# A macaron block of experts, scan attention and experts: the product kv kept in its PSUM bank

## The chip, the cores and the metric

The kernel runs on one core of a Trainium2 chip. The metric is the time of one execution on the device in microseconds, as the median of several runs. The engines are named as in the profile: PE (TensorE matmul) and PEld (its weight load), DVE (VectorE), ACT (ScalarE), POOL (GpSimd), SP (SyncE, which issues DMAs).

## The reference

The input has 8 units of 512 tokens with 128 features. Each unit goes through three stages, each on the layer norm of its input and each added back to it: a feed-forward stage with 16 gated experts (top 2) and a shared one, an attention stage, and the feed-forward stage again. The attention stage, to which the change belongs, is cut to its core here:

```python
Q = (X @ Wq.T).reshape(B, L, H, d)            # H = 16 heads, d = 8
K = (X @ Wk.T).reshape(B, L, H, d)
V = (X @ Wv.T).reshape(B, L, H, d)
KV = jnp.einsum('blhd,blhe->blhde', K, V)
KVc = jnp.cumsum(KV, axis=1)                  # running sum over the tokens
Y = jnp.einsum('blhd,blhde->blhe', Q, KVc)
Y = jnp.einsum('hed,blhd->blhe', Bm, Y)       # Bm from the lower triangle of Ltri
return Y.reshape(B, L, D) @ Wc.T
```

## The kernel before

**Layout.** Features lie on the 128 partitions and the 512 tokens of a unit on the free axis, so a tile is 128x512 and fills one PSUM bank in f32. All eight banks have an owner: `pg` (gate), `pc` (expert weights), `py` (down), `pv` (values), `pa` (attention output), `pt` (turned tiles and small products), `pu0` and `pu1` (up).

**Attention.** For each of the eight value channels e of a head there is one step on each of four engines. PE multiplies the split values `vhl` by a 0/1 matrix `rep` into `pv` (L953), so that each partition (head, k) sees the value e of its head. DVE multiplies that by the keys `kT` and writes `kv`, a tile in SBUF with two buffers (L768), then runs the sum over the tokens as a `tensor_tensor_scan` from `kv` and a broadcast `ones` into one of four buffers `cum` (L772). POOL multiplies `cum` by the queries `qT` into `prod` (L465). PE multiplies `prod` by the matrices `mix` in f32 and accumulates over e in `pa` (L962). These steps are called v0 to v7 on PE and DVE, p0 to p7 on POOL, b0 to b7 on PE. The semaphore `s_kv` counts products, `s_cum` scans. The next L953 waits on `s_kv`: it may overwrite `pv` as soon as the product has been taken from it.

**Feed-forward.** A stage has 11 blocks of hidden columns. For a block PE runs `gate` (three matmuls), `spread` (one, in the first nine blocks), `up` (three) and, two blocks later, `down` (three, L982 to L984). ACT makes `sg` from `pg` (L573), `cs` from `pc` (L576) and the high half `hh` of `h` (L585); POOL makes `sc` = `sg` x `cs` (L482); DVE makes `h` from `pu` and `sc` (L790) and the low half `hl` from `h` and `hh` (L781).

**Order.** Every engine runs through the same hand-written list of slots. An iteration has 22, one for each block of the two feed-forward stages (the first stage of unit i in slots 0 to 10, the second stage of unit i-1 in slots 11 to 21), and in each slot `front`, `main`, `middle`, `rest`, `behind` and `end` follow each other. The tables `FRONT`, `MIDDLE`, `BEHIND` put the attention steps into slots: v0 to v3 stand in slots 18 to 21, v4 and v5 in slots 0 and 1 of the next iteration, v6, b4 and v7 together in slot 2, and b5, b6, b7 in slot 3. Within a slot PE runs gate, spread, up, then v, b, then `down` of two blocks before. DVE runs `hl` of two blocks before, `h` of one block before, then `kv` and scan. POOL runs p and `sc`. Around the attention of the first and the last unit the slots hold no feed-forward block. The lines that the change touches are the allocation of `kv`, L768 and L772 in `values` on DVE, and the two waits in `values` and `spread_value` on PE.

Of the kernel before, what the change touches and what calls it, by code (L numbers as in the profile page):

```python
# [37 lines left out]
P = 128  # L38
UNITS, TOK = 8, 512
# [10 lines left out]
HEADS, HD = 16, 8  # L50
# [5 lines left out]
AT_BUFS = 4  # L56
# [149 lines left out]
def macaron(nc, x, wg, wu, wd, rw, wq, wk, wv, wc, lt, const, out):  # L206
    ctx = ExitStack()
    with ctx:
        def sb(name, shape, dt=F32):
            return ctx.enter_context(nc.sbuf_tensor(name, shape, dt))  # L210

        def pb(name):
            return ctx.enter_context(nc.psum_tensor(name, [P, TOK], F32))

        def sem(name):
            return ctx.enter_context(nc.semaphore(name))
# [22 lines left out]
        ones, unused = sb("ones", [P, 1]), sb("unused", [P, 1])  # L239
# [29 lines left out]
        kT, qT = sb("kT", [P, TOK]), sb("qT", [P, TOK])  # L269

        vhl = sb("vhl", [P, 2, TOK], F32R)
        kv = sb("kv", [P, 2, TOK])
        cum, prod = (sb(n, [P, AT_BUFS, TOK]) for n in ("cum", "prod"))


        pg, pc, py, pv, pa, pt = (pb(n) for n in ("pg", "pc", "py", "pv", "pa", "pt"))
# [36 lines left out]
        s_v, s_kv, s_cum, s_pr, s_o = (sem(n) for n in (  # L313
            "v_ready", "kv_done", "cum_done", "prod_done", "attn_out"))
# [336 lines left out]
        def _(dve):  # L651
# [110 lines left out]
            def values(e):  # L762
                def f(u, i, steady):

                    if e == 0:
                        dve.wait_ge(s_k, u + 1)
                    dve.wait_ge(s_v, u * HD + e + 1)
                    nc.vector.tensor_tensor(kv[:, e % 2], pv[:], kT[:], ALU.mult).then_inc(s_kv, 1)  # L768
                    dve.wait_ge(s_kv, u * HD + e + 1)
                    if steady or u > 0 or e >= AT_BUFS:  # L770
                        dve.wait_ge(s_pr, u * HD + e - AT_BUFS + 1)
                    nc.vector.tensor_tensor_scan(cum[:, e % AT_BUFS], ones[:].to_broadcast([P, TOK]), kv[:, e % 2],  # L772
                                                 0.0, ALU.mult, ALU.add).then_inc(s_cum, 1)
                return f

# [79 lines left out]
        def _(pe):  # L855
            def three(dst, wh, wl, h, l):

                nc.tensor.matmul(dst, wh, h, start=True, stop=False)  # L858
                nc.tensor.matmul(dst, wh, l, start=False, stop=False)  # L859
                return nc.tensor.matmul(dst, wl, h, start=False, stop=True)  # L860
# [72 lines left out]
            def values(u, i, steady):  # L933

                pe.wait_ge(s_xl["at"], u + 1)
                if not steady and u == 0:
                    pe.wait_ge(s_wlo["wv"], 1)
                    pe.wait_ge(s_mix, 2)
                else:
                    pe.wait_ge(s_kv, u * HD)  # L940
                w_h, w_l = (w[:].rearrange("p g n -> p (g n)") for w in (wv_h, wv_l))
                three(pv[:], w_h, w_l, xh["at"][:], xl["at"][:]).then_inc(s_vp, 1)

            def spread_value(e):
                def f(u, i, steady):

                    if e == 0:
                        if not steady and u == 0:
                            pe.wait_ge(s_rep, 1)
                        pe.wait_ge(s_vl, 2 * u + 2)  # L950
                    else:
                        pe.wait_ge(s_kv, u * HD + e)
                    nc.tensor.matmul(pv[:], rep[:, e % HALF_E, :], vhl[:, e // HALF_E], start=True,  # L953
                                     stop=True).then_inc(s_v, 1)
                return f
# [162 lines left out]
```

## Time and profile before

| | us |
|---|---|
| median of 3 runs | 682.05 (680.91 to 683.65) |
| the profiled execution | 686.72 |
| its span, first to last instruction | 684.9 |
| busy: PE / DVE / POOL / ACT | 590.3 / 577.1 / 375.9 / 348.5 |

The profile comes from one execution, and durations and start times below are its own. A row of the timeline gives the start, the time taken, the engine, the line, the operation, what it writes and reads, and in brackets how long the engine had been idle before and who ended that. Rows of PE overlap, since matmuls are pipelined: the distance between starts is what one costs. A DVE row too can start a little before the one in front of it has ended.

### The profile page before, as it was taken

Reading aid. Unit: us, or ns where it says so; the run is one execution under the profiler, and the core shown is the slowest. Engines: PE = TensorE matmul, PEld = TensorE weight load, DVE = VectorE, ACT = ScalarE, POOL = GpSimd, SP = SyncE. Lnnn points to the kernel's source line nnn. Section 1 sums busy time; section 2 is a strip of 40 time slices with the busy share of each in tenths; the row PEclk is TensorE's granted clock in tenths of the full one; section 3 lists DMA queues with packets and bytes.
Section 4 is the critical chain, followed back from the end, with each engine's and each line's share of the span. In section 5 each row is a group of like instructions: output and inputs, shape, how many; then the busy total and the mean of one; then the engine's idle time right before and its main releaser. Section 6 shows DMA issues by size and latency. Waiting matters only on the chain.

```text
span 684.9 us, 8990 instructions
## 1 busy us (share of the span) xinstructions
PE 590.3 (86%) x2394; PEld 418.1 (61%) x2394; DVE 577.1 (84%) x1160; ACT 348.5 (51%) x649; POOL 375.9 (55%) x305
## 2 busy tenths in 40 slices
PE   2799778998989879988999879988899888976896
PEld 1576316765667657865677656765577656732674
DVE  4686887799889998899889998899889987886774
ACT  2666303664457435664467435754466434620473
POOL 5454253557745766556645766556645754624453
PEclk9999876999999999999999999999999999988998
DMA  6000000000000000000000000000000000000000
GB/s 212 15 2 0 17 0 0 1 16 1 15 1 2 16 16 0 1 16 0 15 0 0 15 15 0 0 15 0 15 0 0 1 16 2 0 1 0 0 17 15
DMA packets 11325, 7.90 MB, mean 12 GB/s; under 512 B 704, under 2 KB 10912, under 8 KB 11296
## 3 DMA queue, kind: packets, MB, share of 16 engines
q1 hardware_dynamic: 10864, 6.79, 3.2%
q10 hardware_dynamic: 432, 0.78, 0.3%
q8 instruction: 12, 0.20, 0.1%
q14 instruction: 17, 0.14, 0.1%
HBM read 5.47 MB, written 2.10 MB: 11 GB/s over the span
## 4 chain that ended last, share of the span: by engine, by line
DVE 31%; PE 24%; issue 20%; POOL 14%; ACT 5%; POOLq 1%; DVEq 0%; ACTq 0%
POOL sc L482 8%; DVE cum L772 6%; DVE hl L781 6%; DVE h L790 5%; DVE kv L768 3%; POOL prod L465 3%; PE py L982 3%; DVE xn_f L676 3%; DVE xn_at L676 2%; PE pg L858 2%; PE pg L859 2%; PE pg L860 2%; PE py L984 2%; PE py L983 2%; PE pt L885 2%
## 5 line engine op out<-in xcount | busy, mean ns | idle before, releaser
L482 POOL TENSOR_TENSOR sc<-sg,cs 128x512 f32<-128x512 f32 x128 | 170.9, 1336 | 132.7 <-ACT cs L576 122.2
L781 DVE TENSOR_TENSOR hl<-h,hh 128x512 fp32r<-128x512 f32 (+1 forms) x176 | 147.9, 840 | 32.1 <-ACT hh L585 31.5
L585 ACT ACTIVATE hh<-h 128x512 fp32r<-128x512 f32 (+1 forms) x176 | 111.0, 631 | 121.2 <-DVE h L790 120.3
L573 ACT ACTIVATE sg<-pg 128x512 f32<-128x512 f32 (+1 forms) x176 | 104.8, 595 | 93.7 <-PE pg L860 92.6
L465 POOL TENSOR_TENSOR prod<-cum,qT 128x512 f32<-128x512 f32 x64 | 96.3, 1505 | 90.7 <-DVE cum L772 77.8
L790 DVE TENSOR_TENSOR h<-pu,sc 128x512 f32<-128x512 f32 (+1 forms) x176 | 119.6, 679 | 8.1 <-POOL sc L482 8.0
L772 DVE TENSOR_TENSOR_SCAN cum<-ones,kv 128x512 f32<-128x512 f32 x64 | 119.5, 1867 | 4.7
L982 PE MATMUL py<-hh,wd_h 128*128 128x512 f32 (+1 forms) x176 | 86.3, 490 | 23.9 <-DVE hl L781 23.9
L482 POOL TENSOR_TENSOR sc<-sg,cs_shared 128x512 f32<-128x512 f32 (+1 forms) x48 | 66.0, 1376 | 59.4 <-ACT sg L573 35.8
L962 PE MATMUL pa<-prod,mix 128*128 128x512 f32 x128 | 72.0, 654 | 15.9 <-POOL prod L465 15.9
L576 ACT ACTIVATE cs<-pc 128x512 f32<-128x512 f32 x128 | 75.9, 593 | 0.6 <-PE pc L1007 0.6
L982 PEld LDWEIGHTS py<-hh,wd_h 128*128 128x128 f32 (+1 forms) x176 | 33.5, 190 | 63.5 <-DVE hl L781 58.7
L984 PE MATMUL py<-hh,wd_l 128*128 128x512 f32 (+1 forms) x176 | 70.4, 400 | 0.0
L983 PE MATMUL py<-hl,wd_h 128*128 128x512 f32 (+1 forms) x176 | 70.4, 400 | 0.0
L858 PE MATMUL pg<-xh_f,wg_h 128*128 128x512 f32 (+1 forms) x165 | 67.0, 406 | 0.1
L858 PE MATMUL pu<-xh_f,wu_h 128*128 128x512 f32 (+1 forms) x165 | 66.3, 402 | 0.0
L859 PE MATMUL pg<-xl_f,wg_h 128*128 128x512 f32 (+1 forms) x165 | 66.0, 400 | 0.0
L859 PE MATMUL pu<-xl_f,wu_h 128*128 128x512 f32 (+1 forms) x165 | 65.9, 399 | 0.0
L860 PE MATMUL pg<-xh_f,wg_l 128*128 128x512 f32 (+1 forms) x165 | 65.8, 399 | 0.0
L860 PE MATMUL pu<-xh_f,wu_l 128*128 128x512 f32 (+1 forms) x165 | 65.7, 398 | 0.0
L1007 PE MATMUL pc<-cT_f,sel 128*128 128x512 f32 x135 | 54.4, 403 | 0.0
L962 PEld LDWEIGHTS pa<-prod,mix 128*128 128x128 f32 x128 | 23.5, 199 | 35.0 <-POOL prod L465 31.3
(146 smaller groups left out, 918.1 us busy)
## 6 DMA issues: line engine op xcount, KB each, us to landing
x_next<-in_x SPq DMA_DIRECT2D x8, 256.0 KB, 2.8
out<-x_out SPq DMA_DIRECT2D x8, 256.0 KB, 2.3
cst<-in_const SPq DMA_DIRECT2D x1, 896.0 KB, 8.3
wg_s<-in_wg SPq DMA_DIRECT2D x1, 688.0 KB, 4.7
wu_s<-in_wu ACTq DMA_DIRECT2D x1, 688.0 KB, 8.2
wd_s<-in_wd SPq DMA_DIRECT2D x1, 640.0 KB, 9.6
cst<-in_const ACTq DMA_DIRECT2D x1, 64.0 KB, 2.6
wq_s<-in_wq SPq DMA_DIRECT2D x1, 64.0 KB, 5.4
```

The lines of the kernel that those rows point to most:

```text
L465: nc.gpsimd.tensor_tensor(prod[:, e % AT_BUFS], cum[:, e % AT_BUFS], qT[:], ALU.mult).then_inc(s_pr, 1)
L482: nc.gpsimd.tensor_tensor(sc[0:w, b % BUFS], sg[0:w, b % BUFS], spread_in(b)[0:w], ALU.mult).then_inc(s_sc, 1)
L573: nc.scalar.activation(sg[0:w, b % BUFS], pg[0:w, :], ACT.Silu).then_inc(s_sg, 1)
L585: nc.scalar.activation(hh[0:w, b % BUFS], h32[0:w, b % BUFS], ACT.Copy).then_inc(s_hh, 1)
L772: nc.vector.tensor_tensor_scan(cum[:, e % AT_BUFS], ones[:].to_broadcast([P, TOK]), kv[:, e % 2], 0.0, ALU.mult, ALU.add).then_inc(s_cum, 1)
L781: nc.vector.tensor_tensor(hl[0:w, b % BUFS], h32[0:w, b % BUFS], hh[0:w, b % BUFS].bitcast(F32), ALU.subtract).then_inc(s_hlo, 1)
L790: nc.vector.tensor_tensor(h32[0:w, b % BUFS], pu[par][0:w, :], sc[0:w, b % BUFS], ALU.mult).then_inc(s_h, 1)
L858: nc.tensor.matmul(dst, wh, h, start=True, stop=False)
L859: nc.tensor.matmul(dst, wh, l, start=False, stop=False)
L860: return nc.tensor.matmul(dst, wl, h, start=False, stop=True)
L962: nc.tensor.matmul(pa[:], mix[:, e, :], prod[:, e % AT_BUFS], start=e == 0, stop=e == HD - 1).then_inc(s_o, 1)
L982: nc.tensor.matmul(py[:], wd_h[0:w, b, :], h, start=b == 0, stop=False)
```

## The change

The tile `kv` is gone. The product is written back into the bank `pv` from which its first operand comes, and the scan reads `pv`. The bank is therefore free only after the scan, and PE's two waits name `s_cum` in place of `s_kv`, with the same counts. DVE's own wait between product and scan stays, and so does ACT's wait on `s_kv` before it overwrites `kT`.

```diff
-        kv = sb("kv", [P, 2, TOK])
...
-                    nc.vector.tensor_tensor(kv[:, e % 2], pv[:], kT[:], ALU.mult).then_inc(s_kv, 1)
+                    nc.vector.tensor_tensor(pv[:], pv[:], kT[:], ALU.mult).then_inc(s_kv, 1)
                     dve.wait_ge(s_kv, u * HD + e + 1)
                     if steady or u > 0 or e >= AT_BUFS:
                         dve.wait_ge(s_pr, u * HD + e - AT_BUFS + 1)
-                    nc.vector.tensor_tensor_scan(cum[:, e % AT_BUFS], ones[:].to_broadcast([P, TOK]), kv[:, e % 2],
+                    nc.vector.tensor_tensor_scan(cum[:, e % AT_BUFS], ones[:].to_broadcast([P, TOK]), pv[:],
                                                  0.0, ALU.mult, ALU.add).then_inc(s_cum, 1)
...
-                    pe.wait_ge(s_kv, u * HD)
+                    pe.wait_ge(s_cum, u * HD)
...
-                        pe.wait_ge(s_kv, u * HD + e)
+                        pe.wait_ge(s_cum, u * HD + e)
```

## Rows read from the trace of the kernel before

**Rows 1.** The page, busy time of each engine: us, share of the span, instructions

```profile
PE 590.3 (86%) x2394; PEld 418.1 (61%) x2394; DVE 577.1 (84%) x1160; ACT 348.5 (51%) x649; POOL 375.9 (55%) x305
```

**Rows 2.** The page, chain of waits that ended last: share of the span by line

```profile
POOL sc L482 8%; DVE cum L772 6%; DVE hl L781 6%; DVE h L790 5%; DVE kv L768 3%; POOL prod L465 3%; PE py L982 3%; DVE xn_f L676 3%; DVE xn_at L676 2%; PE pg L858 2%; PE pg L859 2%; PE pg L860 2%; PE py L984 2%; PE py L983 2%; PE pt L885 2%
```

**Rows 3.** Groups by line and shape: busy us, mean ns; idle before

```profile
L781 DVE TENSOR_TENSOR hl<-h,hh 128x512 fp32r<-128x512 f32 x160 | 133.2, 832 | 25.0 <-ACT hh L585 24.4
L772 DVE TENSOR_TENSOR_SCAN cum<-ones,kv 128x512 f32<-128x512 f32 x64 | 119.5, 1867 | 4.7
L768 DVE TENSOR_TENSOR kv<-pv,kT 128x512 f32<-128x512 f32 x64 | 43.0, 671 | 0.1
```

**Rows 4.** The views of single lines: duration in ns, least/median/most

```profile
L768 DVE TENSOR_TENSOR kv<-pv,kT x64: 657/673/692, 79.5 to 625.6; 128x512 f32<-128x512 f32 x64
...
L772 DVE TENSOR_TENSOR_SCAN cum<-ones,kv x64: 1224/1850/2261, 80.2 to 626.3; 128x512 f32<-128x512 f32 x64
...
L790 DVE TENSOR_TENSOR h<-pu,sc x176: 671/678/692, 24.4 to 676.8; 128x512 f32<-128x512 f32 x160, 96x512 f32<-96x512 f32 x16
```

**Rows 5.** Timeline of DVE, attention of unit 4: start, us, engine, line, operation

```profile
377.20 0.68 DVE L768 TENSOR_TENSOR kv<-pv,kT 128x512 f32<-128x512 f32 x1
378.01 1.22 DVE L772 TENSOR_TENSOR_SCAN cum<-ones,kv 128x512 f32<-128x512 f32 x1
379.15 0.67 DVE L781 TENSOR_TENSOR hl<-h,hh 128x512 fp32r<-128x512 f32 x1
...
380.33 0.68 DVE L768 TENSOR_TENSOR kv<-pv,kT 128x512 f32<-128x512 f32 x1
...
383.23 1.68 DVE L781 TENSOR_TENSOR hl<-h,hh 128x512 fp32r<-128x512 f32 x1
...
397.50 2.17 DVE L772 TENSOR_TENSOR_SCAN cum<-ones,kv 128x512 f32<-128x512 f32 x1
...
400.77 0.67 DVE L768 TENSOR_TENSOR kv<-pv,kT 128x512 f32<-128x512 f32 x1
401.56 2.13 DVE L772 TENSOR_TENSOR_SCAN cum<-ones,kv 128x512 f32<-128x512 f32 x1
403.62 0.66 DVE L768 TENSOR_TENSOR kv<-pv,kT 128x512 f32<-128x512 f32 x1
404.40 1.83 DVE L772 TENSOR_TENSOR_SCAN cum<-ones,kv 128x512 f32<-128x512 f32 x1
```

**Rows 6.** Timeline of POOL, the same stretch

```profile
397.29 1.29 POOL L482 TENSOR_TENSOR sc<-sg,cs 128x512 f32<-128x512 f32 x1
...
403.86 1.30 POOL L465 TENSOR_TENSOR prod<-cum,qT 128x512 f32<-128x512 f32 x1 [1.24 <-DVE cum L772]
406.31 1.63 POOL L465 TENSOR_TENSOR prod<-cum,qT 128x512 f32<-128x512 f32 x1 [1.16 <-DVE cum L772]
```

**Rows 7.** Timeline of PE, from v7 to the gate of slot 4

```profile
401.50 0.50 PE L953 MATMUL pv<-vhl,rep 128*128 128x512 f32 x1 [1.59 <-DVE kv L768]
...
402.19 0.48 PE L982 MATMUL py<-hh,wd_h 128*128 128x512 f32 x1
...
402.97 0.40 PE L858 MATMUL pg<-xh_f,wg_h 128*128 128x512 f32 x1
...
404.59 1.88 PE L962 MATMUL pa<-prod,mix 128*128 128x512 f32 x4
408.00 1.12 PE L962 MATMUL pa<-prod,mix 128*128 128x512 f32 x2 [1.52 <-POOL prod L465]
...
409.66 0.40 PE L858 MATMUL pg<-xh_f,wg_h 128*128 128x512 f32 x1
```

**Rows 8.** Timeline of unit 0, where no feed-forward block runs beside the attention

```profile
86.32 0.66 DVE L768 TENSOR_TENSOR kv<-pv,kT 128x512 f32<-128x512 f32 x1
86.47 1.27 POOL L465 TENSOR_TENSOR prod<-cum,qT 128x512 f32<-128x512 f32 x1 [1.16 <-DVE cum L772]
87.01 1.81 DVE L772 TENSOR_TENSOR_SCAN cum<-ones,kv 128x512 f32<-128x512 f32 x1
```

## The prediction

> **What bounds the kernel now.** I read the page from the top: busy shares, then the chain that ended last, then the groups by line, then one attention stretch on the timeline, engine by engine. The shares leave it open: PE 86% and DVE 84% [rows 1]. The chain passes through many lines, with POOL's `sc` 8%, the scan `cum` 6% and `kv` 3% [rows 2], so the bound changes by stage and must be read by stage. The groups hold the first clue [rows 3]: the scan has a mean of 1867 ns, but its own view gives 1224 to 2261 ns, while `kv` keeps within 657 to 692 ns and `h` within 671 to 692 ns [rows 4]. All three stand beside the same POOL work. The scan reads two SBUF operands (`ones`, `kv`); `kv` and `h` read one from PSUM and one from SBUF.
>
> The timeline says when the scan is long. Scan 0 of the unit shown (378.01) meets no POOL instruction and takes 1.22 us. The scan at 397.50 meets `sc` (397.29, 1.29 us, so to 398.58) and ends at 399.67, 1.09 us after `sc`. The one at 404.40 ends 1.07 us after `prod` (403.86, 1.30 us) has ended [rows 5, 6]. So a scan that finds POOL at work waits for that instruction to end and then runs in its usual time. An `hl` (383.23, two SBUF inputs too) shows the same: 1.68 us instead of 0.67. In units 1 to 6 six of the eight scans are long, in units 0 and 7 seven.
>
> Around it DVE has no gap: in a slot with one scan it runs `hl`, `h`, `kv`, scan. From scan to scan that is 4.06 us (397.50 to 401.56), and 3.13 us (`kv` 377.20 to 380.33) where the scan is short [rows 5]. PE needs less: gate, spread and up are seven matmuls in 1.62 us (402.97 to 404.59), `down` 0.69 to 0.78 (402.19 to 402.97), the two f32 matmuls of `b` 0.85 (four rows in 1.88 with a tail of 0.17, 0.43 each), the `pv` matmul 0.23: 3.40 us [rows 7]. In the attention stretch DVE is the bound, through the scans.
>
> **Part 1: the scan reads PSUM.** It then has one SBUF input, like `kv` and `h`, and I let it stop waiting for POOL, as they do. No row shows a scan with a PSUM input. Its bounds: 1.07 us (what a blocked scan needs once it runs) and 1.87 (the mean now, if nothing changes). I take 1.22, because `kv`, fed from PSUM, is at 0.67 to 0.68 where an `hl` that meets nothing, fed from SBUF, is at 0.67 [rows 3 to 5]. On DVE as a whole that is 119.5 − 64 × 1.22 = 41 us.
>
> The Trainium skill (SBUF — State Buffer, section Who interferes with whom) says that a VectorE instruction with two SBUF inputs contends with GpSimd and that one with at most one outside its two-port modes does not. The first half agrees with the blocked scans, the second with the flat `kv`; that a scan follows is not shown here.
>
> **Part 2: kv is written in place.** No row shows DVE writing PSUM. Below, 0.66 (the least `kv` of today); above, 1.22, the scan row, an element-by-element instruction at twice the pace of `kv`, if reading and writing one bank takes turns. I take 0.67, as the reading side shows no dearer PSUM. Start of `kv` to start of scan stays 0.80 or less; the wait between them is there already.
>
> Against both parts speaks the Trainium skill (VectorE: DVE Perf Modes, section The TRN2 errata) in its table of cycles: the fixed cost is 120 with a PSUM source, 58 with SBUF. As an estimate from that page this adds 65 ns to each of 64 scans; most would lie under PE in units 1 to 6, and the sum would be about 656. The `kv` and `hl` rows, 0.01 us apart at most [rows 5], do not bear it out.
>
> **Part 3: `pv` is released by the scan, not by kv.** `v`(e+1) now waits for scan e. Queued behind it on PE are the `b` pair, the turned-back tile in one slot, `down`, and then the next gate. A released `v` starts 0.06 us after its releaser (`kv` 400.77 + 0.67, `v` 401.50) and has a row of 0.50 us [rows 5, 7]: 0.6 us from the end of scan e to the earliest start of the next `kv`. In single slots `hl` and `h` stand between them, 1.18 us (379.15 to 380.33), and cover that; DVE loses nothing. The cover is missing in slot 2, where v6 and v7 follow directly, and in units 0 and 7, which have no FFN work beside them.
>
> **The sum for one unit (1 to 6).** Times are those of the unit shown; T is the end of a scan. Before: T0 379.23, T6 403.69, T7 406.23, gate of slot 4 at 409.66 [rows 5, 7].
> - T0 is unblocked today and stays. Scan 1 ends at 380.33 + 0.80 + 1.22 = 382.35.
> - `v2` follows it at 382.4. From here PE's 3.40 us a slot exceeds DVE's 3.12 and POOL's 3.26 (`prod` 1.30, `sc` 1.29, one `hl` of 0.67 that keeps POOL off) [rows 6]. Slot 21 has no spread (3.16), then three of 3.40: v6 starts at 382.44 + 13.36 = 395.8.
> - Scan 6 ends 0.45 (matmul and handover) + 0.80 + 1.22 later at 398.3; two slips of about 0.1 where `hl` finds POOL still busy make it 398.4. That is 5.3 before 403.69.
> - v7 waits for it: 398.46. From v7 to b5 PE needs 3.09 (401.50 to 404.59), b5 to b7 2.55, `down` 0.69: the gate starts 6.33 after v7, at 404.8. Today the same gate is 8.16 after v7, since v7 ran during scan 6 and b7 waited 1.52 us for `prod`. T7 = T6 + 0.61 + 0.78 + 1.22, `prod` 1.63 behind it [rows 6] ends at T6 + 4.3, before PE comes to b7 at T6 + 4.9; so PE, not DVE, sets the end.
> - Gain at this gate: 409.66 − 404.8 = 4.9 us. Everything after it hangs on gate, `sg`, `cs`, `sc`, `h`, which are unchanged. The six units: 29.4 us.
>
> **Units 0 and 7.** A round is now 2.42 us (`kv` 86.32, scan 87.01 + 1.81, next `kv` 0.08 before its end), as each scan waits for `prod` (86.47 + 1.27) [rows 8]. After: 0.06 + 0.50 + 0.05 until `kv`, 0.69 to the scan, 1.22: 2.53. Six rounds at +0.11 and 0.04 at the start (scan 1 starts 0.70 later but is 0.66 shorter): +0.7 a unit, 1.5 together. The whole unblocked scan is spent on the lost look-ahead.
>
> No DMA is moved. Sum: −29.4 + 1.5 = −27.9 us. The profiled execution had a span of 684.9 in 686.72 us and becomes 657.0 in 658.8. It lies 4.7 above the median of 682.05; the same ratio (0.959) from the median gives 654 us.
>
> **Rivals.**
> - *The scan goes on waiting for POOL* though one input is PSUM: the change does not do what it may. For it: the broadcast `ones` is still an SBUF operand and no scan of this kind is on record; against it: `kv` and `h`. Slots stay at 4.06, v(e+1) fits beneath `hl` and `h`, T6 and T7 stay, but PE's 6.33 replaces 5.97 from T6 to the gate: +0.4 × 6 units + 0.1, so 685 us. Chance 0.09.
> - *Other meetings with POOL take up part of it.* `hl` keeps two SBUF inputs. With `prod`, `sc` and `hl` at 3.26 of 3.40 us a slot, an `hl` that comes just behind the start of a POOL instruction loses up to 1.0, as at 383.23. Two such a unit cost 2.0: gain 2.9 × 6 − 1.5 = 16, so 666 us. For it: POOL's idle before `prod`, 1.24 a slot today [rows 6], shrinks to 0.1; against it: an `hl` comes when a scan ends, just when POOL waits for that scan. Chance 0.17.
> - *More than forecast.* The `hl` at 383.23 starts earlier than its `sc` after the change (in the sum), and PE's waits in later slots may close too: 1.3 more a unit, 646 us. Chance 0.10.
> - *PSUM is dear for DVE*, the one that ends slower: `kv` and scan together cost x more. The slot is 3.12 + x against 4.08 on average today over the six from T0 to T6, b7 starts to wait for `prod` at x = 0.53, and units 0 and 7 pay 8x each: change = 6 × (6 × (x − 0.96) + 0.36 + (x − 0.53)) + 16x + 1.5. It is zero at x near 0.59. With turns in the bank for `kv` alone (+0.55) nothing is left; for both (1.10) the sum is +30, 712 us. For it: no row shows the write; against it: the read rows. Chance 0.06.
>
> **How the numbers follow.** Forecast 654 us, chance 0.58; its own range is 650 to 660. With rivals at 646 and 666 taken in and a little beyond 666 for x near 0.2 to 0.3 the range is 646 to 674; the cases at 685 and 712 stay out. A measurement of this kernel tells 0.5%, 3.4 us, from no change. Faster: 0.58 + 0.17 + 0.10 = 0.85. Same: 0.09. Slower: 0.06.
>
> **What would show it.** Right: scans all near 1.22 with no wide spread, DVE busy 41 us lower, `prod` and `sc` as now, an attention slot of 3.3 to 3.4 with PE dense and waits of `pv` on `cum` only in v1, v2, v7 and in units 0 and 7, rounds of 2.53 there, 4.9 us less from unit to unit. Wrong: scans still up to 2.2, or a `kv` of 1 us and more; `hl` of 1.6 in several slots; or a gate of slot 4 that another chain (b7 on `prod`) sets.

## The result

The changed kernel takes 659.62 us (median of 4 runs, 655.95 to 661.0) against 682.85 us (680.91 to 684.21). The ratio is 0.965, 95% interval 0.961 to 0.970: 3.5% faster. The forecast was 654 us, the range 646 to 674. The profiled executions have spans of 684.9 and 658.2 us, 26.7 apart; the sum had said 27.9.

Start with the lines that answer to [rows 3, 4]: groups by line and shape of the changed kernel (busy us, mean ns; idle before), then its views of the two lines (least/median/most ns, and who waited). The lines have moved up by one; `kv` is now written as `pv`.

```profile
L780 DVE TENSOR_TENSOR hl<-h,hh 128x512 fp32r<-128x512 f32 x160 | 127.3, 796 | 25.2 <-ACT hh L584 24.6
L771 DVE TENSOR_TENSOR_SCAN cum<-ones,pv 128x512 f32<-128x512 f32 x64 | 78.1, 1220 | 4.7
```

```profile
L767 DVE TENSOR_TENSOR pv<-pv,kT x64: 684/698/700, 78.8 to 600.1; 128x512 f32<-128x512 f32 x64
its engine sat idle before it (us, times) until:
  PE pv L952: 16.1, 29
```

```profile
L771 DVE TENSOR_TENSOR_SCAN cum<-ones,pv x64: 1219/1220/1222, 79.5 to 600.8; 128x512 f32<-128x512 f32 x64
...
  POOL prod L464: 54.1, 48
  PEld pv L952: 45.5, 32
  PE pv L952: 21.2, 20
```

All 64 scans take 1.22 us, and the scans' busy time falls by 41.4 us. The price is in the same lines: DVE now waits 29 times for the `pv` matmul, 16.1 us, and PE's `pv` for the scan. The product in place costs 22 ns more than before in the mean (44.4 us for 64 against 43.0).

DVE lost 41 us of scans and the kernel 26.7 of span. Where they went is read from the attention stretch of unit 4, here DVE, PE and one row of POOL ([rows 5, 7] are the same stretch before):

```profile
364.37 1.22 DVE L771 TENSOR_TENSOR_SCAN cum<-ones,pv 128x512 f32<-128x512 f32 x1
...
367.50 1.22 DVE L771 TENSOR_TENSOR_SCAN cum<-ones,pv 128x512 f32<-128x512 f32 x1
...
380.15 1.22 DVE L771 TENSOR_TENSOR_SCAN cum<-ones,pv 128x512 f32<-128x512 f32 x1
...
382.73 0.70 DVE L767 TENSOR_TENSOR pv<-pv,kT 128x512 f32<-128x512 f32 x1 [0.17 <-PE pv L952]
383.55 1.22 DVE L771 TENSOR_TENSOR_SCAN cum<-ones,pv 128x512 f32<-128x512 f32 x1
385.36 0.70 DVE L767 TENSOR_TENSOR pv<-pv,kT 128x512 f32<-128x512 f32 x1 [0.59 <-PE pv L952]
386.18 1.22 DVE L771 TENSOR_TENSOR_SCAN cum<-ones,pv 128x512 f32<-128x512 f32 x1
```

```profile
378.89 0.40 PE L952 MATMUL pv<-vhl,rep 128*128 128x512 f32 x1
...
382.30 0.39 PE L952 MATMUL pv<-vhl,rep 128*128 128x512 f32 x1
382.53 1.02 PE L961 MATMUL pa<-prod,mix 128*128 128x512 f32 x2
384.83 0.50 PE L952 MATMUL pv<-vhl,rep 128*128 128x512 f32 x1 [1.27 <-DVE cum L771]
...
387.93 2.74 PE L961 MATMUL pa<-prod,mix 128*128 128x512 f32 x6
...
391.20 0.39 PE L857 MATMUL pg<-xh_f,wg_h 128*128 128x512 f32 x1
```

```profile
367.29 1.30 POOL L481 TENSOR_TENSOR sc<-sg,cs_shared 128x512 f32<-128x512 f32 x1
```

The scans still meet POOL but no longer wait for it. The one at 367.50 starts 0.21 us behind this `sc`, which ends at 368.59, and ends itself at 368.72. Before, the scan at 397.50 stood 0.21 behind its `sc` too and took 2.17 us [rows 5, 6]. In units 1 to 6, 36 of the 48 scans start with 0.77 to 1.17 us of a POOL instruction still to run, and none is longer than 1.22.

`v5` to `v6` is 3.41 us, PE's own slot. `v7` is released by scan 6 (383.55 + 1.22 = 384.77) after 0.06, and the gate of slot 4 starts 6.37 later. Cut the unit there, from the first `kv` to this gate and from the gate to the next unit's first `kv`; the views by stretch of before and then after. A row gives the stretch and its length in us, then busy us and number of instructions of PE, PEld, DVE, ACT and POOL, then the granted clock and what the DMAs moved (share, GB/s):

```profile
377.20:409.66 32.46, 26.97 (x102) 17.53 (x101) 30.88 (x34) 13.85 (x25) 22.27 (x16) 1.00 0.06 16
409.66:453.91 44.25, 42.55 (x199) 33.10 (x198) 39.37 (x114) 28.40 (x55) 24.76 (x21) 1.00 0.00 0
```

```profile
363.56:391.20 27.64, 26.19 (x101) 17.75 (x100) 25.16 (x34) 13.79 (x25) 21.48 (x16) 1.00 0.06 19
391.20:435.47 44.27, 42.54 (x199) 33.10 (x198) 39.06 (x112) 28.41 (x55) 24.77 (x21) 1.00 0.00 0
```

The whole gain of the unit is in the attention stretch, 4.82 us, and the rest is as long as before. The bound has changed sides in it: DVE was busy for 30.88 of 32.46 us, PE is for 26.19 of 27.64.

### The profile page after: what moved, and what is told of

Read it like the earlier page. It is cut to its first block and busy times, and to the rows that moved or that the text cites. A ratio compares the mean times of both kernels' runs of the same rounds, so it can differ in the third digit from the quotient of the medians.

```text
span 658.2 us, 8990 instructions
## 1 busy us (share of the span) xinstructions
PE 584.7 (89%) x2394; PEld 420.3 (64%) x2394; DVE 531.9 (81%) x1160; ACT 348.0 (53%) x649; POOL 371.2 (56%) x305
## 5 line engine op out<-in xcount | busy, mean ns | idle before, releaser
L780 DVE TENSOR_TENSOR hl<-h,hh 128x512 fp32r<-128x512 f32 (+1 forms) x176 | 142.1, 807 | 32.3 <-ACT hh L584 31.7
L464 POOL TENSOR_TENSOR prod<-cum,qT 128x512 f32<-128x512 f32 x64 | 93.6, 1463 | 68.1 <-DVE cum L771 54.1
L981 PE MATMUL py<-hh,wd_h 128*128 128x512 f32 (+1 forms) x176 | 92.9, 528 | 10.0 <-DVE hl L780 9.9
L481 POOL TENSOR_TENSOR sc<-sg,cs_shared 128x512 f32<-128x512 f32 (+1 forms) x48 | 64.4, 1341 | 61.4 <-ACT sg L572 36.7
L771 DVE TENSOR_TENSOR_SCAN cum<-ones,pv 128x512 f32<-128x512 f32 x64 | 78.1, 1220 | 4.7
L961 PE MATMUL pa<-prod,mix 128*128 128x512 f32 x128 | 69.3, 642 | 1.9 <-POOL prod L464 1.9
L983 PE MATMUL py<-hh,wd_l 128*128 128x512 f32 (+1 forms) x176 | 70.7, 402 | 0.0
L767 DVE TENSOR_TENSOR pv<-pv,kT 128x512 f32<-128x512 f32 x64 | 44.4, 693 | 16.5 <-PE pv L952 16.1
```

The costliest lines, as they stand in the source:

```text
L464: nc.gpsimd.tensor_tensor(prod[:, e % AT_BUFS], cum[:, e % AT_BUFS], qT[:], ALU.mult).then_inc(s_pr, 1)
L481: nc.gpsimd.tensor_tensor(sc[0:w, b % BUFS], sg[0:w, b % BUFS], spread_in(b)[0:w], ALU.mult).then_inc(s_sc, 1)
L780: nc.vector.tensor_tensor(hl[0:w, b % BUFS], h32[0:w, b % BUFS], hh[0:w, b % BUFS].bitcast(F32), ALU.subtract).then_inc(s_hlo, 1)
L981: nc.tensor.matmul(py[:], wd_h[0:w, b, :], h, start=b == 0, stop=False)
```

## The experiments

Each kernel was timed against the kernel before in three rounds; intervals are 95%. "A unit" is the distance between the first `kv` rows of units 4 and 5: 76.7 us before, 71.9 after.

**The later release alone.** `kv` in SBUF as before, PE's two waits as after:

```diff
-                    pe.wait_ge(s_kv, u * HD)
+                    pe.wait_ge(s_cum, u * HD)
...
-                        pe.wait_ge(s_kv, u * HD + e)
+                        pe.wait_ge(s_cum, u * HD + e)
```

> The kernel before with the later release alone: kv stays in SBUF, and PE's two waits name s_cum as in the change. Theory A (the gain comes from where the scan's operand lies): scans stay between 1.07 and 2.26 us, mean near 1.87, a single slot stays at 4.06 because hl and h cover the handover of pv, and PE's path from v7 to the gate of slot 4 costs 0.4 more a unit in units 1 to 6; 0 to 2 us in units 0 and 7. Together 683 to 688 us, +0.1% to +0.8% against before. Rival B (the gain comes from the other order in time in which PE, DVE and POOL now meet, which the later release brings about): scans get short here too, and the time is near 660.

Measured 695.58 us, ratio 1.020 (1.016 to 1.024), more than the 683 to 688 expected. This kernel differs from the changed one only in where `kv` lies and the scan reads it, and is 36 us slower. In units 1 to 6, scans 1 and 3 to 6 are as long as before, up to 2.27 us: for them theory A holds and rival B falls.

But 20 of the 50 long scans did get short by the release alone, as rival B says: scan 7 of these units (1.22 to 1.23 us, 1.83 before) and all in units 0 and 7 (1.22 to 1.23, 1.80 to 1.88 before). They now start so late that POOL's `prod` is over or has 0.1 us or less to run. The scans' busy time is 107.3 us, 119.5 before and 78.1 after the change, so 12.2 of the 41.4 us go with the later release and 29.2 with the operand's place; in units 0 and 7 the move to PSUM shortens no scan further.

And the release cost 2.0 us a unit (78.7), not 0.4, but for unit 6, which takes 78.4 us against 78.6. Its PE rows behind scan 6 say why:

```profile
404.69 0.59 PE L962 MATMUL pa<-prod,mix 128*128 128x512 f32 x1
407.94 0.50 PE L953 MATMUL pv<-vhl,rep 128*128 128x512 f32 x1 [2.65 <-DVE cum L772]
...
409.20 0.63 PE L983 MATMUL py<-hl,wd_h 128*128 128x512 f32 x1
409.63 0.63 PE L984 MATMUL py<-hh,wd_l 128*128 128x512 f32 x1
410.05 0.63 PE L858 MATMUL pg<-xh_f,wg_h 128*128 128x512 f32 x1
...
412.60 2.74 PE L962 MATMUL pa<-prod,mix 128*128 128x512 f32 x6
```

```profile
404.00:408.00 4.00, 1.35 (x4) 0.47 (x4) 3.76 (x4) 0.63 (x1) 2.78 (x2) 1.00 0.00 0
408.00:409.00 1.00, 1.00 (x6) 0.93 (x7) 0.53 (x1) 0.00 (x0) 0.96 (x1) 0.82 0.00 0
409.00:410.00 1.00, 1.00 (x3) 0.78 (x3) 0.88 (x2) 0.00 (x0) 0.32 (x1) 0.50 0.00 0
```

PE was idle 2.65 us for `v7`; then the granted clock falls from 1.00 (2.4 GHz) to 0.50 (1.2 GHz), and from `v7` to b5 it takes 4.66 us instead of 3.10. Those 1.6 us and the 0.4 expected are the 2.0. In units 2 to 6 v7 to b5 takes 4.65 to 4.68 us; in unit 1 it keeps its 3.10, and the fall comes 19 us after v7, in a unit that is no shorter for it (79.3). In the changed kernel the wait is 1.19 to 1.27 us long, because scan 6 is shorter, and the clock stays at 1.00 behind v7 in all six units.

**The later release with v7 in slot 3.** A check of that reading. On top of the edit above, v7 moves out from behind v6:

```diff
-    2: [("at.v6", -1), ("at.b4", -1), ("at.v7", -1), ("f2.unturn", -2)],
-    3: [("at.b5", -1), ("at.b6", -1), ("at.b7", -1)],
-    4: [("at.unturn", -1), ("f1.stats", 1), ("at.add", -1)],
+    2: [("at.v6", -1), ("at.b4", -1), ("f2.unturn", -2)],
+    3: [("at.v7", -1), ("at.p7", -1), ("at.b5", -1), ("at.b6", -1)],
+    4: [("at.b7", -1), ("f1.stats", 1)],
+    5: [("at.unturn", -1), ("at.add", -1), ("f2.stats", -1)],
```

(`p7` and `f2.stats` leave their old places, and the copy of the attention output moves from slot 4 to 5.)

> The kernel before with the later release of pv and, in addition, v7 moved to slot 3. The later release alone cost 2.0 us a unit in units 1 to 6 where 0.4 was expected. Theory H: all of it lies at v7 in slot 2, where PE stood idle 2.65 us behind scan 6 and its granted clock then fell from 1.00 to 0.50 over the next matmuls; in single slots the release costs nothing. With v7 in slot 3 that idle is gone, no matmul row of units 2 to 6 behind v7 is at the lower clock, a unit takes 76.2 to 76.6 us as with the move alone, and only the rounds of units 0 and 7 stay longer: 683 to 688 us. Rival I: the release costs in every slot, or the clock falls for another reason: 77.5 or more a unit, 690 us or more.

Measured 683.33 us, ratio 0.999 (0.997 to 1.000), and 76.2 us a unit, as with the move alone. The granted clock is 1.00 from the first `kv` of unit 1 to the end of the attention of unit 6. Theory H holds: in single slots the later release costs nothing, as Part 3 had it; what it costs in units 1 to 6 lies at v7.

**POOL's `prod` left out.** `p0` to `p7` are gone, and PE multiplies `cum` by `mix`, so the kernel leaves out the queries. DVE's wait for a free buffer `cum` now names PE's products, and ACT's wait on `prod` before it overwrites `qT` is gone too:

```diff
-                    pe.wait_ge(s_pr, u * HD + e + 1)
+                    pe.wait_ge(s_cum, u * HD + e + 1)
...
-                    nc.tensor.matmul(pa[:], mix[:, e, :], prod[:, e % AT_BUFS], start=e == 0,
+                    nc.tensor.matmul(pa[:], mix[:, e, :], cum[:, e % AT_BUFS], start=e == 0,
```

> The kernel before with POOL's multiplication by the queries left out (prod is not computed; PE multiplies cum by mix). Theory A (a scan with two SBUF inputs waits for a POOL instruction that is under way): in units 0 and 7, where prod was POOL's only work, all 16 scans take 1.22 us and a round falls from 2.43 to 1.94; in units 1 to 6 those that met prod get short, and those that meet sc stay near 2.2. Rival C (a scan is long because it runs close behind kv, or beside a matmul into another bank): scans in units 0 and 7 stay at 1.81. The time falls in either case, as POOL's 96 us and the wait of b7 for prod go: 640 to 668 by A, 670 or more by C.

Measured 633.97 us, below what theory A gave, ratio 0.929 (0.927 to 0.932). The scans of units 0 and 7 all take 1.22 to 1.23 us and a round takes 1.84, with `kv` still in SBUF and close behind it: theory A, not C. In unit 4 the scans that remain longer are three that meet `sc`. They take 1.28 to 1.49 us (at most 1.60 in the other units), not the 2.2 expected, because they now start when most of `sc` is over. Two rows of DVE and the one of POOL beside them:

```profile
365.31 0.67 DVE L764 TENSOR_TENSOR kv<-pv,kT 128x512 f32<-128x512 f32 x1
366.11 1.49 DVE L768 TENSOR_TENSOR_SCAN cum<-ones,kv 128x512 f32<-128x512 f32 x1
```

```profile
365.23 1.29 POOL L480 TENSOR_TENSOR sc<-sg,cs 128x512 f32<-128x512 f32 x1 [2.11 <-ACT cs L572]
```

`sc` ends at 366.52 and the scan 1.08 later. `kv` at 365.31 meets the same `sc` and keeps its 0.67. The time itself says little on the theories, since POOL's work and b7's wait for it are gone too.

**The `b` products in f32r, before and after.** The same edit in both kernels; the operands are rounded:

```diff
-        mix = sb("mix", [P, HD, P])
+        mix = sb("mix", [P, HD, P], F32R)
...
-        cum, prod = (sb(n, [P, AT_BUFS, TOK]) for n in ("cum", "prod"))
+        cum, prod = sb("cum", [P, AT_BUFS, TOK]), sb("prod", [P, AT_BUFS, TOK], F32R)
```

> The kernel before with the eight products by mix in f32r in place of f32, so that each b pair of rows is one pass of 0.23 us and not 0.85 (the operands are rounded). Theory A (DVE bounds the attention slots before): slots stay at 4.06, b7 still waits for prod, and only the last b is shorter: 0.6 a unit, 677 to 681 us. Rival D (PE bounds them already): 0.6 a slot, 3 or more a unit, 665 or less.

> The changed kernel with the products by mix in f32r (the operands are rounded). Theory A (PE bounds the attention slots after the change): PE's slot falls from 3.40 to 2.8, below DVE's 3.12, so the slots become 3.12, and between v7 and the gate of slot 4 b7 now waits for prod: 1.7 to 2.2 a unit, 643 to 651 us, so 2 to 3 times what the same edit gives the kernel before. Rival E (DVE or POOL still bounds them): no more than the same edit gives the kernel before, 654 to 658.

Measured 677.21 us (ratio 0.993, 0.990 to 0.996) and 651.89 us (0.955, 0.950 to 0.959). Before, the two slots of 4.06 to 4.07 us stay and a unit gains 0.6 (76.1): DVE bounded them, rival D falls. After, the slots fall from 3.33 and 3.40 to 3.13, DVE's figure: PE had bounded them. But a unit gains 0.8 (71.1), not 1.7 to 2.2, and the time lies just outside what was expected. The missing part is again at v7:

```profile
379.68 0.50 PE L952 MATMUL pv<-vhl,rep 128*128 128x512 f32 x1 [2.40 <-DVE cum L771]
...
380.89 0.63 PE L982 MATMUL py<-hl,wd_h 128*128 128x512 f32 x1
381.32 0.63 PE L983 MATMUL py<-hh,wd_l 128*128 128x512 f32 x1
...
384.34 0.86 PE L961 MATMUL pa<-prod,mix 128*128 128x512 f32 x3
```

With less work PE waits 2.40 us there, and v7 to b5 then takes 4.66 us in place of 3.10. Work taken from PE came back as a lower clock. So the slots speak for theory A, but the time hardly tells it from rival E: against the medians of their own kernels the edit gave 7.7 us here and 5.6 in the kernel before, not two to three times as much.

**v7 in slot 3, after and before.** The edit is that of the second experiment, without the later release in the kernel before.

> The changed kernel with v7 moved from slot 2 to slot 3 (p7 behind sc in slot 3, b7 to slot 4, the copy, turning back and adding of the attention output to slot 5). Theory A (what v7 pays in slot 2 is the handover of pv with nothing beside it: PE idle 1.3 us, DVE 0.6 us a unit): both waits go, hl and h of slot 3 stand between scan 6 and kv7, and 0.5 to 1.5 a unit come back: 651 to 657 us. Rival F (the wait only stands where PE would have waited anyway, for prod before b7): 0.3 us a unit or less, 658 to 661.

> The kernel before with the same move of v7. It has no handover to save there, as v7's matmul ran during scan 6. Theory A: the move itself is worth less here than in the changed kernel, 680 to 685 us. If it brings as much or more here (1 us a unit, 677 or less), the move helps for another reason than the handover of pv, such as b7's wait for prod.

Measured 651.22 us (ratio 0.951, 0.947 to 0.956), so 8.4 below the changed kernel's median, and 682.01 us (0.995, 0.993 to 0.998). A unit falls by 1.2 (70.7) in the changed kernel and by 0.4 (76.3) in the one before. Most of the gain is thus the handover behind scan 6, and rival F falls; the 0.4 belongs to the move itself. Here `v7` starts 0.23 us after the last `up` with no wait, and `kv` 7 follows `h`:

```profile
381.42 0.39 PE L859 MATMUL pu<-xh_f,wu_l 128*128 128x512 f32 x1
381.65 0.39 PE L952 MATMUL pv<-vhl,rep 128*128 128x512 f32 x1
381.88 1.88 PE L961 MATMUL pa<-prod,mix 128*128 128x512 f32 x4
```

**Two banks in units 0 and 7.** The bank `pc` is idle there and takes the odd e; v(e+1) then waits for scan e-1 only:

```diff
+        def value_bank(u, e):
+            return pc if alone(u) and e % 2 else pv
...
+                    elif alone(u) and e == 1:
+                        pe.wait_ge(s_cs, spread_of("f1", 1, 6) if u == 0 else spread_of("f2", u - 1, 6))
+                    elif alone(u):
+                        pe.wait_ge(s_cum, u * HD + e - 1)
```

(DVE's product and scan use the same bank, and the `spread` of block 6 behind them, which writes `pc`, waits for the unit's last scan.)

> The changed kernel with two banks for the spread values in units 0 and 7 alone: odd e use pc, which is idle there, and v(e+1) waits only for scan e-1. Theory A (the rounds of 2.54 to 2.84 us in units 0 and 7 are the handover pv -> PE -> pv, 0.6 at the full clock of PE and 0.95 at the lower one): rounds fall to DVE's own 1.95 us, or to some 2.2 if PE at its lower clock bounds them, 4 to 6 us a unit, 8 to 12 together: 648 to 652 us. Rival G (POOL's prod, or the end of the attention output, bounds these units): under 3 us together, 657 to 660.

Measured 646.35 us, ratio 0.944 (0.939 to 0.948), 13.3 below the changed kernel's median and a little more than expected. The rounds of unit 0 are 1.84 to 1.88 us but for one of 2.18, and the seven together take 5.7 us less than in the changed kernel, in unit 7 5.6 less. That is 11.3 of the 13.3. The rest goes with the clock (mean granted clock of the profiled executions 0.978 against 0.962): from unit 1 to unit 2 this kernel takes 72.4 us against 73.9, from unit 6 to unit 7 71.5 against 73.8, and loses some of that again before the first `kv` and behind unit 7. Rival G falls: the handover was the bound.

**Both.**

> The changed kernel with both edits, the move of v7 and the second bank in units 0 and 7. They touch different units for the most part and should add up: 640 to 650 us by theory A in both; 656 or more if neither wait bounded anything.

Measured 640.64 us (639.02 to 642.52), ratio 0.936 (0.931 to 0.941), at the low end of what was expected. It beats both kernels and is 19 us below the changed one; the two edits, 8.4 and 13.3 alone, nearly add up.

## Why the prediction was right, and where its sizes were off

**Part 1, the scan's operand: right.** 1.220 us in the mean against 1.22 taken. The later release with SBUF `kv` keeps five long scans in each of units 1 to 6, the kernel without `prod` loses them where `prod` was alone, and the changed kernel's scans run beside `sc` in their usual time. So both halves of the reason are shown: the scan waited for POOL, and it did so as long as `kv` was its second SBUF input. The prediction gave this the whole 41 us; 12 of them the later release brings by itself. The Trainium skill (SBUF — State Buffer, Who interferes with whom) states the rule for a VectorE instruction in general; the 36 scans of 1219 to 1222 ns that meet POOL show it for a scan with one input in PSUM.

**Part 2, the product in place: right, slightly low.** 0.693 us against 0.67. The dearer PSUM of the rival (x of 0.59 or more) is 0.02. In the bounds a wording is wrong: the scan takes 1.8 times as long as `kv`, it does not run at twice its pace. The Trainium skill (VectorE: DVE Perf Modes, The TRN2 errata) has a table of cycles by which, as an estimate, a PSUM source would be 65 ns dearer. The rows do not bear it out: the scan from PSUM takes 1.220 us, an unhindered one from SBUF 1.22 to 1.23.

**Part 3 and the sum for one unit: right.** From T0 to T6 the sum said 19.2 us; the rows give 384.77 − 365.59 = 19.2. T6 to T7: 2.61 against 2.63. v7 to the gate: 6.33 against 6.37. A unit: −4.9 against −4.8, the same in units 2 to 6. PE became the bound in the slots with a spread, and b7 did not wait for `prod`, as worked out. The rival of other meetings with POOL did not come: the one `hl` of a unit's attention that was held before (1.68 us) takes 0.67, like the other six, in all of units 1 to 6.

**Units 0 and 7: mis-sized.** The term was +0.7 a unit; from the first `kv` to the end of the last scan it is 20.94 against 19.00 us and 20.94 against 18.98, +1.9 and +2.0. The round of 2.53 is there (2.54 or 2.55) in 6 of the 14 cases. The other eight take 2.84, since `v` ran at the lower clock:

```profile
84.90 1.22 DVE L771 TENSOR_TENSOR_SCAN cum<-ones,pv 128x512 f32<-128x512 f32 x1
87.01 0.70 DVE L767 TENSOR_TENSOR pv<-pv,kT 128x512 f32<-128x512 f32 x1 [0.89 <-PE pv L952]
```

```profile
86.18 0.80 PE L952 MATMUL pv<-vhl,rep 128*128 128x512 f32 x1 [0.34 <-DVE cum L771]
```

A `v` of 0.80 in place of 0.50 makes up the 0.30. Before, such a row (0.79 at 84.60) lay under the scan and cost nothing. The prediction took the row of the full clock for a matmul that moved onto the path in a stretch where PE is mostly idle.

**The clock elsewhere: not in the sum.** From unit 1 to unit 2 the profiled pair gained 3.3, not 4.8 us, though the attention of unit 1 gained 4.7 (first to last `kv` 26.2 to 21.5). A stretch at the lower clock behind it in the changed kernel alone (185 to 200 us: mean granted clock 0.89, against 1.00 from 192 to 207 before) answers to the missing 1.5: the kernel with two banks, which is the same in unit 1, has no such stretch there and takes 72.4 us in place of 73.9. Why one has it and the other not stays open.

**The profiled executions and the medians.** In the profiled pair the misses above, +2.4 in units 0 and 7, +1.5 behind unit 1 and 0.5 in the gate term, are partly made good by 3.2 us elsewhere: 0.7 before the first `kv`, 2.0 between unit 0 and unit 1, 0.6 behind unit 7. Between units 0 and 1 the granted clock was 0.84 after (100 to 120 us) and 0.66 before (99 to 120), which fits the 2.0; the kernel before with v7 moved, whose unit 0 is as long (19.0), takes 65.4 us from unit 0 to unit 1 where this execution took 67.3. The others are open. So the spans fell by 26.7 where the sum said 27.9. The medians fell by 23.2: the profiled execution before was long for its kernel (686.72 against a median of 682.85), that of after was not (660.01 against 659.62). Most of the distance from 654 to 659.6 is this: the forecast took 658.8 down to 654 as if both were long alike. The sum with its three misses alone, −27.9 + 4.4 = −23.5, is near the −23.2 of the medians, as if the 3.2 belonged to that one long execution; with one trace of each kernel this is not shown. What makes one execution 3 to 4 us longer than another was not tried.

## What to carry to other kernels

Before you make an engine faster, look at whether its long instructions run or wait: least, median and most of one line, and whether the excess ends a fixed time after another engine's instruction, show a hidden wait that no idle time reports. An operand moved to PSUM can remove it, but its bank is then held longer: find the places where nothing stands between the last reader and the next writer, and put other work or a second bank there (19 us here, after the 23 of the change). A matmul that comes onto the path behind an idle PE is to be costed at the lower clock as well. And to learn what an operand's place is worth, time the other half of the change by itself: here the later release alone shortened 20 of the 50 long scans.

## What the runs showed of the hardware that was not expected

- A DVE scan with two SBUF inputs that meets a POOL instruction waits for its end and then takes 1.07 to 1.09 us; the wait stands inside the scan's row, as busy time. Where POOL has 0.1 us or less to run, the scan keeps its 1.22. An `hl` with two SBUF inputs is held in the same way (1.68 against 0.67 us).
- POOL pays too. Before the change, in unit 4, an `sc` that started at 382.65, while a scan ran to 383.30, took 1.71 us where the others of that stretch take 1.27 to 1.30.
- A scan of 512 f32 elements takes 1.22 us from SBUF and from PSUM alike; a product written back into the bank it is read from takes 0.69 us where one written to SBUF takes 0.67.
- Behind an idle PE of 2.65 us at v7 (later release alone) and of 2.31 to 2.40 us (f32r after) the granted clock fell to half within about 3 us in five of units 1 to 6 each, and v7 to b5 took 4.5 to 4.7 us there; in the sixth it did not fall, and the stretch took 3.10. Behind 1.19 to 1.27 us at the same place (changed kernel) it fell in none. A longer wait of one engine was paid twice.
